# Attention in a two-layer kernel: one reduce for the maxima of two heads, three pairs of PSUM banks shared by maxima and scores, V products between the second maxima and the second scores

## The edit

One `tensor_reduce` takes the maxima of two heads, from two banks. Six banks become three pairs that maxima and scores take in turn (max 0, st 0, max 1, st 1, ...); each use waits for the reader of the use three places before. The transposes move to a bank of their own, `p_x`. In each unit the V products move from behind the second scores to between the second maxima and the second scores.

```diff
+PAIRS = 2 * 4 * T
 def bank_order():
     order = []
-    for w in range(4 * T):
-        order += [("max", 4 * w + n) for n in range(4)]
...
+    for p in range(PAIRS):
+        order += [("max", p), ("st", p)]
     return order + [None] * (-len(order) % TURNS)
...
-        p_st = ps("p_st", [P, 2, 2, L])
-        p_r = ps("p_r", [P, TURNS, L])
+        p_r = ps("p_r", [P, TURNS, 2, L])
         p_o = ps("p_o", [P, L])
+        p_x = ps("p_x", [P, L])
...
                 if kind == "max":
+                    return max_done, (b + 1) * PAIRS + PAIRS + p + 1
+                return exp_done, b * PAIRS + p + 1
...
+            def max_scores(b, u, p):
+                wait_bank(b - 1, "max", p)
+                for e in range(2):
+                    j, _, t, _ = max_place(2 * p + e)
+                    q, k = (x[e * ROWS:e * ROWS + SR, u, j] for x in (qs, ks))
+                    nc.tensor.matmul(p_r[:, bank("max", p), e], q[:, t * P:(t + 1) * P], k, start=True, stop=True).then_inc(s_done, 1)
...
+            def scores(b, u, p):
+                w, x = p // 2, p % 2
+                g, t = w // T, w % T
+                wait_bank(b, "st", p)
+                for y in range(2):
+                    q, k = (z[y * ROWS:(y + 1) * ROWS, u, 2 * g + x] for z in (qs, ks))
+                    last = nc.tensor.matmul(p_r[:, bank("st", p), y], k[:, t * P:(t + 1) * P], q, start=True, stop=True)
+                last.then_inc(st_done, 1)
...
-                    for x in range(2):
-                        for n in range(2 * x, 2 * x + 2):
-                            if more:
-                                max_scores(b + 1, 1 - u, 4 * w + n)
-                        for n in range(2 * x, 2 * x + 2):
-                            scores(b, u, w, n, first)
-                    if w > 0:
-                        products(b, u, w - 1, first)
-                    elif not first:
-                        products(b - 1, 1 - u, UNITS - 1, False)
+                    for p in range(2 * w, 2 * w + 2):
+                        if more:
+                            max_scores(b + 1, 1 - u, p)
+                        if p % 2 == 1:
+                            if w > 0:
+                                products(b, u, w - 1, first)
+                            elif not first:
+                                products(b - 1, 1 - u, UNITS - 1, False)
+                        scores(b, u, p)
...
-            def maxima(b, n):
-                _, _, t, h = max_place(n)
-                dve.wait_ge(s_done, b * SCORES + n + 1)
-                nc.vector.tensor_reduce(nmax[:, t, h:h + 1], p_r[:, bank("max", n)], AX.X, ALU.max,
+            def maxima(b, p):
+                _, _, t, h = max_place(2 * p)
+                dve.wait_ge(s_done, b * SCORES + 2 * p + 2)
+                nc.vector.tensor_reduce(nmax[:, t, h:h + HQ + 1:HQ], p_r[:, bank("max", p)], AX.X, ALU.max,
                                         negate=True).then_inc(max_done, 1)
```

More of the change, by code:

```diff
@@ L360, with bank @@
 TURNS = 3
+PAIRS = 2 * 4 * T
 def bank_order():
     order = []
-    for w in range(4 * T):
-        order += [("max", 4 * w + n) for n in range(4)]
[L368 to L375, removed]
+    for p in range(PAIRS):
+        order += [("max", p), ("st", p)]
     return order + [None] * (-len(order) % TURNS)
 BANK_ORDER = bank_order()
-def bank(kind, n):
-    return BANK_ORDER.index((kind, n)) % TURNS
+def bank(kind, p):
+    return BANK_ORDER.index((kind, p)) % TURNS
 def attention(nc, A, R):
@@ L411, in attention @@
         nmT = sb("nmT", [3 * HH, L], BF16)
-        p_st = ps("p_st", [P, 2, 2, L])
-        p_r = ps("p_r", [P, TURNS, L])
+        p_r = ps("p_r", [P, TURNS, 2, L])
         p_o = ps("p_o", [P, L])
[L416 to L420, removed]
+        p_x = ps("p_x", [P, L])
+        p_to = p_x[:].rearrange("p (t g c) -> p t g c", t=T, g=4)
+        p_nm = p_x[0:3 * HH, 0:L // 2].bitcast(BF16)
         stacked = R["stacked"]
@@ L525, in _, with taken, wait_bank @@
         def _(pe):
[L526 to L530, removed]
+            def taken(b, kind, p):
+                if isinstance(b, int) and (b < 0 or kind == "max" and b >= B - 1):
                     return None
                 if kind == "max":
[L533 to L540, removed]
-                for back in range(1, len(BANK_ORDER) // TURNS):
[L542 to L548, removed]
+                    return max_done, (b + 1) * PAIRS + PAIRS + p + 1
+                return exp_done, b * PAIRS + p + 1
+            def wait_bank(b, kind, p):
+                at = BANK_ORDER.index((kind, p))
+                for back in range(1, len(BANK_ORDER) // TURNS):
+                    before, q = (b, at - back * TURNS) if at >= back * TURNS else (b - 1, at - back * TURNS + len(BANK_ORDER))
+                    found = BANK_ORDER[q] and taken(before, *BANK_ORDER[q])
                     if found:
@@ L560, in turn_max @@
             def turn_max(b, hf, opening=False):
                 pe.wait_ge(parts_done, b * 2 + hf + 1)
-                if not opening:
-                    wait_bank(b - 1 + hf, "nm", hf)
+                if hf == 0 and not opening:
+                    pe.wait_ge(at_done, b * 4 - 2)
+                elif hf == 1 and isinstance(b, int) and b == 0:
+                    pe.wait_ge(nmT_kept, 1)
+                elif hf == 1:
+                    pe.wait_ge(at_done, b * 4 - 1)
                 for t in range(T):
-                    last = nc.tensor.transpose(p_nm(hf, opening)[:, t * P:(t + 1) * P], nmp[:, t].rearrange("p c h -> p (c h)"),
+                    last = nc.tensor.transpose(p_nm[:, t * P:(t + 1) * P], nmp[:, t].rearrange("p c h -> p (c h)"),
@@ L589, in products, with turn_out @@
                 last.then_inc(pv_done, 1)
-            def turn_out(b, g):
+            def turn_out(b, g, more=True):
                 pe.wait_ge(o_kept, b * 4 + g + 1)
-                wait_bank(b + 1 if g == 3 else b, "out", g)
+                if g == 2 and more:
+                    pe.wait_ge(nmT_kept, b * 2 + 3)
+                elif g == 3 and more:
+                    pe.wait_ge(nmT_kept, b * 2 + 4)
+                elif g == 0 and isinstance(b, int) and b == 0:
+                    pe.wait_ge(nmT_kept, 2)
+                else:
+                    pe.wait_ge(at_done, b * 4 + g)
                 for t in range(T):
-                    last = nc.tensor.transpose(p_r[:, bank("out", g), t * P:(t + 1) * P], os_t[:, t::T], R["ident"][:])
+                    last = nc.tensor.transpose(p_x[:, t * P:(t + 1) * P], os_t[:, t::T], R["ident"][:])
                 last.then_inc(to_done, 1)
@@ L626, in batch @@
                     if w % T == 1 and w > T:
-                        turn_out(b, w // T - 1)
+                        turn_out(b, w // T - 1, more)
                     if w == UNITS // 2 + 3 and more:
@@ L641, in _ @@
             products(B - 1, 1, UNITS - 1, False)
-            turn_out(B - 1, 3)
+            turn_out(B - 1, 3, False)
         @block.scalar
@@ L649, in keep_max @@
                     act.wait_ge(nm_out, (b * 2 + hf) * 16)
-                nc.scalar.activation(nmT[:], p_nm(hf, first and hf == 0), ACT.Copy).then_inc(nmT_kept, 1)
+                nc.scalar.activation(nmT[:], p_nm, ACT.Copy).then_inc(nmT_kept, 1)
             def keep_out(b, g, first=False):
@@ L663, in batch @@
                             act.wait_ge(pv_done, b * UNITS + w - 1)
-                        nc.scalar.activation(pr[:, w % 2, 2 * x:2 * x + 2], p_st[:, x], ACT.Exp).then_inc(exp_done, 1)
+                        nc.scalar.activation(pr[:, w % 2, 2 * x:2 * x + 2], p_r[:, bank("st", 2 * w + x)], ACT.Exp).then_inc(exp_done, 1)
                     if w == 0 and not first:
@@ L693, in split_max @@
                 part = [nmp[:, :, c] for c in range(3)]
-                dve.wait_ge(max_done, b * SCORES + (hf + 1) * (SCORES // 2))
+                if isinstance(b, int) and b == 0:
+                    dve.wait_ge(max_done, (hf + 1) * (SCORES // 2))
+                else:
+                    dve.wait_ge(max_done, b * PAIRS + PAIRS + (hf + 1) * (PAIRS // 2))
                 steps.add(nc.vector.tensor_copy(part[0], m))
@@ L708, in normalize @@
                     dve.wait_ge(at_done, b * 4 + g)
-                nc.vector.reciprocal(rden[:], p_to(g)[:, :, :, HD]).then_inc(b_dve_r, 1)
+                nc.vector.reciprocal(rden[:], p_to[:, :, :, HD]).then_inc(b_dve_r, 1)
                 dve.wait_ge(b_dve_r, b * 4 + g + 1)
                 nc.vector.tensor_tensor(at[:, u].rearrange("p (e j) t c -> p j e (t c)", e=2)[:, 2 * g:2 * g + 2],
-                                        p_to(g)[:, :, :, 0:HD].rearrange("p t g c -> p g t c"),
+                                        p_to[:, :, :, 0:HD].rearrange("p t g c -> p g t c"),
                                         rden[:].rearrange("p t g -> p g t").unsqueeze(3).to_broadcast([P, 4, T, HD]),
@@ L720, in batch @@
                     if more:
```

(4 more changed lines are left out.)

## The program it belongs to

```python
xn = _layernorm(x, axis=-1)
...
qkv = (x @ W_qkv + b_qkv).reshape(B, D, 3, H, p).transpose(2, 0, 3, 1, 4)
q, k, v = (qkv[0], qkv[1], qkv[2])
scores = jax.nn.softmax(jnp.einsum('bhip,bhjp->bhij', q, k), axis=-1)
out = jnp.einsum('bhij,bhjp->bhip', scores, v)
return out.reshape(B, D, N)
```

## The kernel as it stood

| what | value |
|---|---|
| median of three runs | 1626.33 us |
| the profiled execution: time, span | 1627.99 us, 1625.6 us |
| maxima in attention (L687, VectorE) | 448 reduces, 277.8 us busy, mean 682 ns |
| exponentials (L664, ScalarE) | 256 of 128x1024, 259.6 us busy, mean 1024 ns |
| V products (L587, TensorE) | 1024 matmul records, 138.1 us busy |
| 448 to 496 us: busy PE, DVE, ACT | 41.48, 42.14, 35.22 us of 48.00 |
| 544 to 560 us (last batch): busy PE, DVE, ACT | 13.91, 6.20, 14.50 us of 16.00 |
| granted TensorE clock, 240 to 560 us | 1.00 of full speed |

### Its profile

One profiled execution on the slowest core, in us unless ns is written; L12 is line 12 of the kernel. 1 busy time (PEld: TensorE's weight loads), 2 busy tenths in 40 slices (PEclk: granted clock), 3 DMA queues, 4 the chain that ended last, 5 costly groups with the idle time before them and its releaser, 6 DMA issues. The chain is left out here.

```text
span 1625.6 us, 22417 instructions
## 1 busy us (share of the span) xinstructions
PE 1215.0 (75%) x5892; PEld 602.0 (37%) x5892; DVE 1206.9 (74%) x2132; ACT 844.5 (52%) x1287; POOL 770.7 (47%) x674
## 2 busy tenths in 40 slices
PE   5779788888888849970777768965677776776775
PEld 3445312222222219970444348921232332332332
DVE  7668778888888405534767535568899999999996
ACT  3533167777777838860212213476655555555552
POOL 3221274460000000007884270057889888888884
PEclk8789889999999979995778888989789899999998
DMA  3557023241211014442221513210000000000001
GB/s 113 180 159 216 4 71 117 83 133 38 54 51 38 16 41 111 131 123 61 70 69 64 159 48 84 74 37 26 0 1 0 1 1 1 0 0 1 0 1 52
DMA packets 133756, 98.69 MB, mean 61 GB/s; under 512 B 27247, under 2 KB 119873, under 8 KB 133665
## 3 DMA queue, kind: packets, MB, share of 16 engines
q1 hardware_dynamic: 125473, 80.86, 17.1%
q0 software_dynamic: 8192, 16.79, 3.3%
HBM read 48.89 MB, written 40.24 MB: 55 GB/s over the span
## 5 line engine op out<-in xcount | busy, mean ns | idle before, releaser
L1852 POOL TENSOR_TENSOR y_dbu<-y_du,y_bs 128x512 f32<-128x512 f32 x256 | 321.2, 1280 | 60.6 <-ACT y_bs L1932 59.8
L1987 DVE TENSOR_TENSOR_SCAN y_h<-y_p_da,y_dbu 128x512 f32<-128x512 f32 x256 | 298.9, 1207 | 19.4 <-POOL y_dbu L1852 16.9
L664 ACT ACTIVATE pr<-p_st 128x1024 f32<-128x1024 f32 x256 | 259.6, 1024 | 90.0 <-PE p_st L576 85.1
L687 DVE TENSOR_REDUCE nmax_sb<-p_r 128x1 f32<-128x512 f32 x448 | 277.8, 682 | 30.7 <-PE p_r L558 28.3
L1885 PE MATMUL y_p_y<-y_hc,ident_sb 128*128 128x512 f32 x512 | 272.3, 651 | 27.7 <-DVE y_yz L2005 16.2
L1947 ACT ACTIVATE y_p_da<-y_dl,A_neg_sb 128x512 f32<-128x512 f32 x256 | 177.0, 692 | 197.7 <-DVE y_h L1987 197.6
L558 PE MATMUL p_r<-ks_sb,qs_sb 48*128 48x512 bf16 x448 | 133.0, 393 | 50.4 <-DVE nmax_sb L687 39.6
L1885 PEld LDWEIGHTS y_p_y<-y_hc,ident_sb 128*128 128x128 f32 x512 | 100.6, 206 | 128.2 <-issue 66.8
L587 PE MATMUL p_o<-pr,va 128*32 128x512 f32 x1024 | 138.1, 612 | 0.8 <-ACT pr L664 0.4
L503 POOL TENSOR_TENSOR acc_sb<-acc_sb,att 128x512 f32<-128x512 f32 (+1 forms) x8 | 10.1, 1263 | 257.0 <-DMA att<-heads_out 257.0
L576 PE MATMUL p_st<-qs_sb,ks_sb 64*128 64x512 bf16 x512 | 120.6, 387 | 3.5 <-ACT pr L664 3.1
(11 more groups left out here) (283 smaller groups left out, 2100.3 us busy)
## 6 DMA issues: line engine op xcount, KB each, us to landing
a_table<-zeros_sb SPq DMA_DIRECT2D x1, 7168.0 KB, 32.0
axs<-a_table SPq DMA_DIRECT2D x28, 256.0 KB, 2.9
a_answers<-ay SPq DMA_DIRECT2D x28, 256.0 KB, 2.4
bw_sb<-in_L_ffn_gate_up_proj SPq DMA_DIRECT2D x1, 4096.0 KB, 13.9
q_parts<-qk_p SPq DMA_DIRECT2D x8, 384.0 KB, 2.6
k_parts<-qk_p SPq DMA_DIRECT2D x8, 384.0 KB, 3.3
qs_sb<-q_parts SPq DMA_DIRECT2D x32, 96.0 KB
ks_sb<-k_parts SPq DMA_DIRECT2D x32, 96.0 KB
```

What stands on the lines that cost most here:

```text
L664: nc.scalar.activation(pr[:, w % 2, 2 * x:2 * x + 2], p_st[:, x], ACT.Exp).then_inc(exp_done, 1)
L687: nc.vector.tensor_reduce(nmax[:, t, h:h + 1], p_r[:, bank("max", n)], AX.X, ALU.max, negate=True).then_inc(max_done, 1)
L1852: nc.gpsimd.tensor_tensor(dbu[:, n % 2, c], du[:, u, c], bs[:, n % 2], ALU.mult).then_inc(dbu_done, 1)
L1987: nc.vector.tensor_tensor_scan(h[:, n % 4, c], p_da[:, c], dbu[:, n % 2, c], 0.0, ALU.mult, ALU.add).then_inc(h_done, 1)
```

## Expected

The prediction took a loop through ScalarE as the bound: 46.6 us plus 1.6 and 0.6 gives 48.8 us a batch, 0.5 more than before, 3.5 us over seven batches, hence 1630 us, range 1611 to 1650 us.

## Timing with the edit

Run time went down by 0.67%.

The changed kernel takes 1615.99 us (median of four runs, 1611.84 to 1617.67) against 1626.07 us before: ratio 0.9933, 95% interval 0.9912 to 0.9955, so 10 us or 0.7% faster. The forecast was 1630 us, slower, with a range from 1611 to 1650 us. The profiled execution took 1617.67 us, its span is 1616.0 us.

A forecast was written before the change was run, and what follows sets the result against it.

The forecast's parts named there:

- 16 loops of 2.91 us: In each batch with maxima, 16 units, each set by a loop through ScalarE of 2.91 us, together 46.6 us.
- 1.6 us for copies of the V output: In each batch with maxima, the copy delays the next products in the loop, about 0.4 us four times.
- 0.6 us for the rest: In each batch with maxima, an allowance of 0.6 us for side work other than the V output copies.
- the order closes a loop of one unit through ScalarE: V products ahead of second scores close a loop: second maxima, products, second scores, exponential, next second maxima; 2.91 us against 2.70.
- The 0.50 us from scores to exponential: Term of the unit's loop: 0.50 us from start of second scores to start of their exponential.
- VectorE's slack would mostly hide splits and normalizing: In batches with maxima, VectorE gains some 0.5 us of slack a unit, so splits and normalizing mostly hide.
- the strongest way to the other side: Copies, turns and splits all fit the loop's slack: batch 46.6 us, kernel near 1614 us; chance of faster 0.34.
- stays bound by ScalarE: The last batch, which has no maxima, was to stay limited by ScalarE; no change in time was given.
- The 48.3 us of a batch before: Starting time of a batch with maxima before the change: 43.2 us of undisturbed units plus 5.1 us from disturbed ones.

## Review

### Why the prediction was wrong

The forecast was 1630 us and slightly slower; the kernel takes 1616 us and is faster. The main cause of the measured outcome: in the seven batches that also compute maxima, a unit of work (16 of them make a batch) is no longer set by VectorE's reduces but by a loop of second maxima, V products, second scores, exponential and the next second maxima. That loop is longer than the old unit (2.83 against 2.70 us, in units without side work), but it leaves VectorE and TensorE slack that takes up the side work of some units, that is the transposes (turns), the splits of the maxima and the normalizing: the time of a steady batch beyond 16 undisturbed units falls from 5.27 to 1.52 us, and the batch from 48.47 to 46.80 us. The seven batches save 16.1 us, and the last batch, which has no maxima, gives 9.7 us of it back.

The step that turned the forecast to slower is its sum for one of the seven batches: 16 loops of 2.91 us, 1.6 us for copies of the V output and 0.6 us for the rest, 48.8 us, 0.5 more than before. The changed kernel takes 46.80 us there, 1.67 less than before. Two of the three terms, the loop and the copies, were too long; the last batch was wrong the other way.

- **That the order closes a loop of one unit through ScalarE: right.** With the second exponential shortened by 0.42 us the undisturbed unit fell by 0.43, to 2.40 us; with two reduces of 512 in place of one of 1024 it stayed at 2.83 us.
- **Its size, 2.91 us: 0.08 too long.** By starts the terms are 0.32, 1.00, 0.43 and 1.08. The 0.50 us from scores to exponential was read in the kernel before, and measures 0.43 us here. Over 16 units that is 1.3 us a batch.
- **That VectorE's slack would mostly hide splits and normalizing: right, and more than was allowed.** The copy of the V output was put at 0.4 us each, and 0.6 us for all else, 2.2 us a batch; units with the copy measure 2.99 us, 0.16 over the undisturbed, 0.64 us for the four, and all disturbances come to 1.52 us, so that the rest, 0.88 us, was put too low. This step of the sum and the one before made a batch 48.8 us where it takes 46.8. The case given as the strongest way to the other side, that all of this hides in a loop of 2.91 us, gave a batch of 46.6 us and 1614 us in all. That both come near 46.8 and 1616 us is luck: the loop is shorter, not everything hides, and the total holds the loss of the last batch.
- **That the last batch "stays bound by ScalarE": wrong, by 9.7 us.** Products that wait for the unit's last exponential now stand ahead of the scores that feed the next ones, and without maxima this is the longest loop there is: 2.51 us a unit, 0.57 of it with ScalarE idle. The trace of before, with six exponentials in a row, could have told how little room there was. With the products put back behind the second scores in the last batch alone, that batch takes 34.2 in place of 43.2 us and the kernel 1605.9 us.
- **The two mistakes had opposite signs,** 2 us too much in each of seven batches and 9.7 us too little in the last, so the forecast landed nearer than its parts, by luck.
- **The 48.3 us of a batch before, from which the sum started,** is a wait of GpSimd for the output of attention, without GpSimd's own work. The starts of that addition lie 48.0 to 50.1 us apart in these batches, and product groups give 48.47 us. The reading was unsound, but cost only 0.2 us a batch.

Of the 9.6 us between the two profiled spans, 5.0 us lie behind attention, in stages whose code is the same, and attention began 1.8 us later. Seven profiles, one of them of the kernel before with only the products moved, have 1036.5 to 1038.8 us there and the one of before alone 1043.7, so it is probably that execution; no run shows its cause.

No part of the change that was run brings the gain by itself; the merged reduce and the bank of its own for the turns were only taken away, not tried alone. The shared pairs and merged reduce without the new place of the products take 1651.6 us: the loop then runs through a reduce, 3.06 us, and a turn costs 0.8 us again. The new place of the products alone, in the kernel before, takes 1650.7 us; the units with transposes of maxima and of the output all grow there, and why stays open. With both, but the transposes left in the rotation, 1631.6 us: a turn holds the pair that the second maxima need, and a steady batch takes 48.5 us, as before the change. The merged reduce, which the change seems to be about, is worth least: with two reduces in its place the kernel takes 1621.7 us. The Trainium skill, Perfetto Trace Analysis, section Matmul Optimizations, advises to use all eight PSUM banks. The run with the turns in the rotation uses seven and loses 15.6 us against eight, which agrees; the kernel before used eight as well, so it matters what the eighth is for.

### What to carry to other kernels

When work on one engine seems to set the pace, list for each unit the loops through the shared buffers and the in-order queue, and ask which engines get slack: a slightly longer loop that passes by the engine with the irregular side work can beat a shorter one that runs through it. In this kernel side work in the loop was paid in full (0.8 us a turn where the loop ran through a reduce), and beside it almost nothing (0.05 us, in the unit behind). And check each change of order in the batches where part of the work is missing (first, last): there another loop can be the longest, and a cheap condition on the order may be all that is needed: with the products put back behind the second scores in the last batch alone, the kernel took 1605.9 us in place of 1616.0.

### What the runs showed of the hardware

Reduces that follow each other without a wait start closer than one takes: four of 512 took 2.48 us and one 0.682, so (2.48 - 0.682) / 3 = 0.60 us apart; four of 1024 took 4.61 us and one 1.218, so 1.13 us apart.

```profile
425.71 4.61 DVE L678 TENSOR_REDUCE nmax_sb<-p_r 128x2 f32<-128x1024 f32 x4
```

Merging two therefore saves 2 x 0.60 - 1.13 = 0.07 us, not the 0.15 us that 2 x 0.682 - 1.218 suggests. The Trainium skill, VectorE: DVE Perf Modes, section on the TRN2 errata, counts 120 cycles plus one for each element at 0.96 GHz for a PSUM source; by it one would take 658 and 1192 ns (estimates from that page), and the traces show 682 and 1218.

Exponentials overlap in the same way: six took 5.61 us where one takes 1.02, so (5.61 - 1.02) / 5 = 0.92 us apart.
